# Key terms of four heads in four 32-column groups, spread by two transfers through memory, with the stage borders reordered

## The edit

The key terms of four heads are made by four matmuls of one group, each with bq broadcast to 32 columns only and its result in 32 of the 128 partitions. ScalarE copies the group once, to a staging tile; one transfer writes one row per head to memory, a second one reads the four rows back to all 128 partitions, into a buffer `BQ` of its own, from which DVE adds. There are eight groups instead of sixteen pairs. In `tile0` the group is made at the end of the tiles with p = 1; in the last tile it is made earlier, and `ac` of the last head later. At the border before attention in layer 1 the second half of the first scores comes after the two `vw`; DVE's loop over the pairs of layer 1 is unrolled, with the `fc_low` casts spread over it.

```diff
+        bq_stage = sb("bq_stage", [P, CK])
-        AC = sb("AC", [P, DC + 1, B, H, S2])
+        AC = sb("AC", [P, DC, B, H, S2])
+        BQ = sb("BQ", [P, H, B, S2])
-        bqk_bank = [bank6[:, :], bank4[:, :]]
+        bqk_bank = [bank6[:, 0:CK], bank4[:, 0:CK], s_banks[:, 1, 0:CK]]
 # SyncE
+            def key_term(k):
+                sp.wait_ge(bqk_out, k + 1)
+                sp.dma_start(key_terms, bq_stage[0:P:CT, :]).then_inc(bq_kept, 16)
+            def key_term_to_all(k, at):
+                sp.wait_ge(bq_kept, 16 * (k + 1))
+                sp.dma_start(BQ[:, bass.ds(at, SLOTS)].rearrange("p h b t -> p (h b t)"),
+                             key_terms.rearrange("(a h) t -> a (h t)", a=1).to_broadcast([P, SLOTS * CK])).then_inc(bq_in, 16)
...
+            with sp.Fori(1, H // SLOTS) as r:
+                head_round(r)
+                key_term(r - 1)
+                key_term_to_all(r - 1, SLOTS * (r - 1))
+            key_term(H // SLOTS - 1)
+            key_term_to_all(H // SLOTS - 1, H - SLOTS)
+            head_round(H // SLOTS)
...
                 query_out(h)
                 if h + 2 < LAYERS * H:
                     keys_values(h + 2)
+                if h % SLOTS == 1:
+                    key_term(h // SLOTS - 1)
+                elif h % SLOTS == 2:
+                    key_term_to_all(h // SLOTS - 1, h - 2 - SLOTS - H)
+            key_term(LAYERS * H // SLOTS - 1)
+            key_term_to_all(LAYERS * H // SLOTS - 1, H - SLOTS)
 # ScalarE
-            def bqk_copy(k, hh, layer=0):
-                act.wait_ge(bqk_mm, k + 1)
-                nc.scalar.copy(AC[:, DC, :, hh, :], bqk_bank[layer].rearrange("p (h b t) -> p b h t", h=2, b=B))\
-                    .then_inc(bqk_out, 1)
+            def bqk_copy(group, layer=0):
+                act.wait_ge(bqk_mm, group + 1)
+                if some(group):
+                    act.wait_ge(bq_in, 16 * group)
+                nc.scalar.copy(bq_stage[:], bqk_bank[layer]).then_inc(bqk_out, 1)
...
                 vo0_copy(i)
-                bqk_copy(i, bass.ds(h1, 2))
+                if p and next_tile:
+                    bqk_copy(b)
...
+            bqk_copy(LAYERS * B - 1, 1)
             first_exp(1)
 # VectorE
-                        AC[:, DC, bass.ds(b, 1)].rearrange("p a h t -> p (a h) t"), ALU.add).then_inc(sx_done, 1)
+                        BQ[:, :, bass.ds(b, 1), :].rearrange("p h a t -> p h (a t)"), ALU.add).then_inc(sx_done, 1)
...
-                dve.wait_ge(bqk_out, (layer + 1) * HP)
+                dve.wait_ge(bq_in, 16 * SLOTS * (layer + 1))
...
-            fc_low(0)
-            fc_low(1)
-            normal_ahead(1)
-            pair1(HP + 1, 1, 2)
-            fc_low(2)
-            fc_low(3)
-            with dve.Fori(SLOTS + 1, LAYERS * SLOTS - 1) as r:
-                for k in range(2):
-                    pair1(2 * r + k, 2 * r + k - HP, 2 * k)
+            pair1(HP + 1, 1, 2)
+            normal_ahead(1)
+            fc_low(0)
+            for k in range(HP + 2, LAYERS * HP - 2):
+                pair1(k, k - HP, 2 * (k % 2))
+                if k < HP + 5:
+                    fc_low(k - HP - 1)
 # TensorE
-            def bqk(k, h, w, layer=0):
-                pe.wait_ge(headcols, k + 1)
-                if some(k):
-                    pe.wait_ge(bqk_out, k)
-                if layer == 0:
-                    pe.wait_ge(ac_out, h + 2)
-                for j in range(2):
-                    last = mm(bqk_ps(layer, w + j), bq_now[:, w + j:w + j + 1].to_broadcast([P, P]), kT[:, w + j], skip_group_check=True)
+            def bqk(group, layer=0):
+                pe.wait_ge(headcols, 2 * group + 2)
+                pe.wait_ge(kT_out, SLOTS * group + SLOTS)
+                if some(group):
+                    pe.wait_ge(bqk_out, group)
+                if layer == 0:
+                    pe.wait_ge(ac_out, SLOTS * group + SLOTS)
+                for j in range(SLOTS):
+                    last = mm(bqk_bank[layer][CT * j:CT * j + CT], bq_now[:, j:j + 1].to_broadcast([P, CT]), kT[:, j],
+                              skip_group_check=True)
                 last.then_inc(bqk_mm, 1)
...
                 turn0(i, p, 1)
-                pe.wait_ge(bqk_out, i)
+                if not next_tile:
+                    bqk(b, 2)
+                elif some(b):
+                    pe.wait_ge(bqk_out, b)
                 ac(h1, w1)
...
-                ac(h2, w2)
-                if not next_tile:
+                if next_tile:
+                    ac(h2, w2)
+                else:
                     first_scores(0, 0)
                 turn0(i, p, 3)
                 if next_tile:
                     vw(h2, w2)
+                else:
+                    ac(h2, w2)
...
-                bqk(i, h1, w1)
+                elif p:
+                    bqk(b)
...
-                first_scores(layer, 1)
                 if layer == 0:
+                    first_scores(layer, 1)
                     turn_back0(TILES - 1)
                 for j in range(2):
+                    if layer and j:
+                        pe.wait_ge(half_sx, 2)
                     vw(heads - 2 + j, SLOTS - 2 + j, 1 if layer else 2)
+                if layer:
+                    first_scores(layer, 1)
...
+                if group is not None and not ahead:
+                    bqk(group, 1)
                 ac(h, w, 1)
...
-                bqk(k, h, w, 1)
+                if ahead:
+                    bqk(group, 1)
```

More of the change, by code:

```diff
@@ L233, in vw_ps @@
             return vw_bank[layer][w % 2].rearrange("p (b d) -> p b d", b=2)
-        def bqk_ps(layer, w):
-            return bqk_bank[layer][:, w % 2 * CK:w % 2 * CK + CK]
         sx_ps = s_banks[:, 0:2, :]
@@ L281, in build @@
         headcols = sem("headcols")
+        bq_kept, bq_in = sem("bq_kept"), sem("bq_in")
+        key_terms = nc.dram_tensor("key_terms", (SLOTS, CK), F32).ap()
         vw_mm, vw_even_out, vw_odd_out = (sem(n) for n in ("vw_mm", "vw_even_out", "vw_odd_out"))
@@ L337, in _, with head_round @@
             sp.dma_start(hcols[:, H:, :], heads_d[H:, :, W_BV:].rearrange("h p c -> p h c")).then_inc(hcols2_in, 16)
-            with sp.Fori(1, H // SLOTS + 1) as r:
+            def key_term(k):
[5 more added lines that the diff above has]
+                             key_terms.rearrange("(a h) t -> a (h t)", a=1).to_broadcast([P, SLOTS * CK])).then_inc(bq_in, 16)
+            def head_round(r):
                 for w in range(SLOTS):
@@ L438, in gamma_beta, with head_columns @@
                                    ALU.add).then_inc(x1_done, 1)
-            def head_columns(k, w):
-                if not (isinstance(k, int) and k < 2):
-                    pool.wait_ge(bqk_mm, k - 1)
+            def head_columns(k, w, group):
+                if some(group):
+                    pool.wait_ge(bqk_mm, group)
                 pool.tensor_tensor(bq_now[:, w:w + 2].unsqueeze(2), hcols[:, bass.ds(2 * k, 2), C_BQ:C_BQ + 1],
@@ L451, in pair0 @@
                     if not (first and p == 0):
-                        head_columns(i, 2 * p)
+                        head_columns(i, 2 * p, b)
                     if p == 0:
@@ L488, in _ @@
             columns_of(0, FIRST_COLS, 0)
-            head_columns(0, 0)
+            head_columns(0, 0, 0)
             pool.wait_ge(v0_out, 2)
@@ L502, in _ @@
             for k in range(2):
-                head_columns(HP + k, 2 * k)
+                head_columns(HP + k, 2 * k, B)
             pool.wait_ge(m_done, HALF)
@@ L516, in _ @@
                 for k in range(2):
-                    head_columns(2 * r + k, 2 * k)
+                    head_columns(2 * r + k, 2 * k, r)
             pool.wait_ge(out_bias_done, 2)
@@ L649, in tile0 @@
                 pT0_copy(i, 1)
+                if not next_tile:
+                    bqk_copy(b, 2)
                 exp0(i, p, 1)
@@ L659, in tile0 @@
                     vw_odd(h1, hp, w1)
-                else:
-                    ac_copy(h2, bass.ds(h2, 1), w2)
                 pT0_copy(i, 3)
+                ac_copy(h2, bass.ds(h2, 1), w2)
                 if next_tile:
-                    ac_copy(h2, bass.ds(h2, 1), w2)
                     vw_odd(h2, hp, w2)
@@ L697, in _ @@
             vo0_copy(0)
-            bqk_copy(0, bass.ds(0, 2))
             exp0(1, 1, 0)
@@ L777, in _, with pair1 @@
             attention(0)
-            def pair1(k, at, w, last=False, high=None):
+            def pair1(k, at, w, last=False, high=None, group=None):
                 h, hp = 2 * k, bass.ds(at, 1)
                 after = (w + 2) % SLOTS
+                if group is not None and not last:
+                    bqk_copy(group, 1)
                 ac_copy(h, bass.ds(2 * at, 1), w, 1)
@@ L794, in pair1 @@
                     high(h + SLOTS + 1, w + 1)
-                bqk_copy(k, bass.ds(2 * at, 2), 1)
                 if last:
@@ L811, in _ @@
                 for k in range(2):
```

(33 more changed lines are left out.)

## The computation

```python
B, Q, S2 = 4, 256, 64                       # batches, tokens, keys
D, H, K, F = 256, 16, 128, 1024
qh = (layer_norm(x) @ wq + bq).reshape(B, Q, H, K)
kh = (ctx @ wk + bk).reshape(B, S2, H, K)
logits = einsum('bqhk,bthk->bhqt', qh, kh) / sqrt(K)
# = (layer_norm(x) @ (wq kh^T) + bq . kh) / sqrt(K)     bq . kh is the key term, the same for every query
weights = softmax(logits with one more key, bias_k)
x = x + (weights @ vh).reshape(B, Q, H * K) @ wo + bo
```

## Baseline

| what | value |
|---|---|
| time, median of 3 runs | 379.06 us (378.80 to 379.28) |
| profiled execution: its own time, its span | 378.74 us, 376.9 us |
| busy over the span: PE, DVE, ACT, POOL | 363.7 (96%), 273.9 (73%), 193.0 (51%), 82.4 us (22%) |
| chain of waits that ended last | PE 77%, DVE 11%, ACT 4%, issue 3%, DMA 2% |
| transfer of 128 KB to memory (`out_dram<-X`), issue to landing | 1.9 us |
| transfer of 512 KB from memory (`ring`), issue to landing | 3.5 us |
| one row of memory to all partitions, 128 KB (`rows`), issue to landing | 9.2 us |

### Profiler output for the unedited kernel

The page is one execution under the profiler, slowest core; times in us unless marked ns, Lnnn a source line. Parts: engine busy times, 40 slices in busy tenths (PEclk is TensorE's granted clock), DMA queues, the critical chain, the costliest instruction groups (busy, mean ns, idle before and its releaser), DMA issues.

```text
span 376.9 us, 6490 instructions
## 1 busy us (share of the span) xinstructions
PE 363.7 (96%) x2164; PEld 288.0 (76%) x2164; DVE 273.9 (73%) x443; ACT 193.0 (51%) x360; POOL 82.4 (22%) x154
## 2 busy tenths in 40 slices
PE   7899999999999999999999999999999999999996
PEld 6678888888887666666688999986666676779896
DVE  1695976976879797989983784538888999484451
ACT  2456667667667433333357676755233436545220
POOL 1040404414315205122110200000111133616000
PEclk9999999999999999999999999999999999999999
DMA  7980321321312032300002374410000000000001
GB/s 227 348 215 25 111 77 40 111 57 54 112 49 64 2 112 68 158 0 0 0 15 70 85 200 139 135 30 0 0 3 0 0 0 3 0 0 30 28 2 56
DMA packets 18264, 24.74 MB, mean 66 GB/s; under 512 B 5953, under 2 KB 14785, under 8 KB 17857
## 3 DMA queue, kind: packets, MB, share of 16 engines
q1 hardware_dynamic: 17152, 24.12, 20.7%
q10 hardware_dynamic: 1088, 0.31, 0.4%
HBM read 23.38 MB, written 1.05 MB: 65 GB/s over the span
## 4 chain that ended last, share of the span: by engine, by line
PE 77%; DVE 11%; ACT 4%; issue 3%; DMA 2%; POOL 2%; ACTq 0%; DVEq 0%; POOLq 0%
PE bank L1280 29%; PE s_banks L1280 23%; PE bank L1348 4%; PE s_banks L1285 4%; PE s_banks L1287 3%; PE s_banks L1286 3%; PE bank L1596 3%; PE bank L1286 2%; PE bank L1287 2%; PE bank L1285 2%; DMA xT<-in_xT_dram 2%; DVE mx L1092 2%; DVE sx L1088 2%; DVE sm L1099 1%; ACT pxm L715 1%
## 5 line engine op out<-in xcount | busy, mean ns | idle before, releaser
L1280 PE MATMUL bank<-VW,pT 128*128 128x256 f32 (+1 forms) x256 | 59.5, 384 | 2.0 <-ACT pT L721 1.2
L1280 PE MATMUL s_banks<-AC,hT 128*128 (+1 forms) x124 | 56.1, 593 | 0.5 <-issue 0.5
L1280 PEld LDWEIGHTS bank<-VW,pT 128*128 128x128 f32 x256 | 47.3, 190 | 11.3 <-issue 2.7
L721 ACT COPY pT<-bank 128x512 f32<-128x512 f32 x32 | 17.5, 588 | 59.7 <-PE bank L1596 59.6
L1280 PEld LDWEIGHTS s_banks<-AC,hT 128*128 128x128 f32 x124 | 23.2, 190 | 23.1 <-issue 22.4
L413 POOL TENSOR_TENSOR ve<-mv,eps 128x1 f32<-128x1 f32 x20 | 4.7, 235 | 160.1 <-DVE mv L858 160.1
L1280 PE MATMUL s_banks<-ctxT,ring 128*128 128x256 f32 x144 | 34.4, 379 | 0.0
L1280 PE MATMUL bank<-ring,vT 128*128 128x256 f32 x128 | 32.7, 380 | 0.0
L975 DVE COPY VW<-bank 64x512 f32<-64x512 f32 (+1 forms) x32 | 21.8, 683 | 12.7 <-PE bank L1280 12.2
L1280 PEld LDWEIGHTS s_banks<-ctxT,ring 128*128 128x128 f32 x144 | 26.7, 190 | 3.3
L627 ACT COPY VW<-bank 64x512 f32 (+1 forms) x32 | 18.6, 582 | 20.3 <-PE bank L1280 20.2
(11 more groups left out here) (163 smaller groups left out, 825.6 us busy)
## 6 DMA issues: line engine op xcount, KB each, us to landing
ring<-in_heads_dram SPq DMA_DIRECT2D x20, 512.0 KB, 3.5
ring<-in_heads_dram SPq DMA_DIRECT2D x24, 256.0 KB, 2.9
fc<-in_fc_dram SPq DMA_DIRECT2D x2, 1024.0 KB, 6.3
X<-in_x_tok_dram SPq DMA_DIRECT2D x1, 1024.0 KB, 10.9
out_dram<-X SPq DMA_DIRECT2D x8, 128.0 KB, 1.9
xT<-in_xT_dram SPq DMA_DIRECT2D x1, 768.0 KB, 12.0
w<-in_w_dram SPq DMA_DIRECT2D x2, 320.0 KB, 5.9
rows<-in_rows_dram SPq DMA_DIRECT2D x4, 128.0 KB, 9.2
```

Source lines behind the costliest of these rows:

```text
L1280: return nc.tensor.matmul(out, lhsT, rhs, start=(k == 0), stop=(k == n - 1), **kw)
```

## Measured

The kernel now needs 1.6% less time.

The changed kernel takes 372.98 us (median of 4 runs, 372.83 to 373.32); the kernel before, run beside it, 379.14 us. The ratio is 0.9843, with a 95% interval of 0.9831 to 0.9855: 6.2 us less. Forecast were 370.7 us, 8.4 us less, in a range of 367.8 to 374.5.

What follows compares the result with a forecast made beforehand. TensorE was taken to bound both head-preparing stages. Gains of 3.4 us (tiles with p = 0), 4.5 us (layer 1) and some 0.5 us (borders) sum to 8.4 us, giving 370.7 us, range 367.8 to 374.5.

Steps and rivals of the forecast that it cites:

- The mechanism: In both head-preparing stages TensorE bounds; four 32-column matmuls run side by side, sixteen pairs' 14 us become 5 us, gross gain 9.
- What fails to arrive in the tiles with p = 1: Layer 0, end of tiles with p = 1: a group's saving, about 0.3 us, becomes a wait of PE for exp.
- four times 0.86: Layer 0, tiles with p = 0: each loses its pair of key terms altogether and gains in full, 3.4 us.
- 0.6 us for a group: Each group of eight 32-column records: 0.54 us of columns plus shape change, about 0.6 us; eight groups 5 us.
- 0.1 us for changing shape: Around each group of 32-column matmuls: an estimated 0.1 us on TensorE for changing shape, within the group's price.
- the forecast's terms: Layer 1: eight pairs of 0.86 us go and four groups of about 0.6 come, 6.9 less 2.4, 4.5 us.
- 0.5 us from filled waits: At the borders: the change may give some 0.5 us by filling PE's waits.
- a last round trip of key terms through memory that just fits: Last border: copy 0.6 us, transfers of 1.9 and about 3 us just fit some 5 us before DVE's add.

## Review

### Why the prediction came out 2.3 us too low

**The mechanism held.** The forecast was that TensorE bounds both stages that prepare heads, that four matmuls in 32-column groups run side by side, and that the time falls by what leaves TensorE's path. The key terms' busy time fell from 17.2 to 5.0 us. With the four matmuls of a group put into the same 32 columns, all else as changed, the kernel took 381.38 us, 8.5 us more than the changed one by the ratios to the kernel before, and more than the kernel before itself. The main cause of the 6.2 us is that the four matmuls run at once: without that there is no gain. From such a group's start to the next matmul it is 1.82 us one after another and 0.54 side by side, and the 1.28 us between are six of eight records at 0.215 us. The Trainium skill's page TensorEngine Tiling (Array Packing), section Overview, gives up to four times for a dimension of 32; the trace agrees.

**What fails to arrive in the tiles with p = 1 was seen.** The forecast said that in these tiles exp ends just as the transposes that need it start, so that the saving there becomes a wait. A step from one tile's scores to the next's with such an end in it took 13.78 us before and 13.77 after, with new waits of 0.3 to 0.5 us on exp.

**The step that failed first: "four times 0.86" for the tiles with p = 0.** Three of them gave 0.86 us each (in the loop, steps of 15.25 us became 14.39). The fourth, the last tile with p = 0, gave 0.06 (from the scores of the next tile to the transposes that need their exp 9.74 us became 9.68): it has no query product for a next batch, 1.9 us of PE work, so exp binds there too: it waits 1.22 us for DVE's subtract, and PE 0.62 us for exp. The layer 0 sum is 2.6 us, not 3.4. The waits on exp hang on the order of DVE's program: with the moments and the normal put behind the softmax the four of them vanished, but DVE then stood waiting for GpSimd and PE waited 5.6 us for the attention output instead, and the kernel took 378.26 us (375.97 us in the one run whose clock stayed full); with the normal alone moved the steps fell by 0.2 us each, and the time, 372.75 us, can't be told from 372.98.

**The term that was too small: 0.6 us for a group.** In layer 1, where a group stands between full-array matmuls, two pairs of heads went from 14.35 to 13.44 us, and two old pairs were 1.73, so the group costs 0.82 us. The steps around it show 0.76: 0.09 us more than usual in front of it, 0.57 from its start to the next matmul, and 0.10 more in the four records that begin there. The other 0.06 us came with a wait of TensorE for a DVE result. With one key column in place of 256 in these groups 0.44 of the 0.82 us stayed, 0.36 by the same steps, so what the forecast put at 0.1 us for changing shape, an estimate that no row bore out, is 0.3 to 0.4, the loads and starts of the eight records included. In layer 0 the group takes 0.54 us from its start to the next matmul. It stands behind other 32-column matmuls there, and the way back from them was paid before the change as well: the old pair took 0.97 us to the next matmul there and 0.86 in layer 1. The Trainium skill's page TensorEngine Tiling (Array Packing) says, under Key Properties, that changing the tiling mode drains the engine; the trace agrees so far as 0.36 us stay with hardly any columns. The loop of layer 1, six pairs against three groups, gave 2.79 us, where the forecast's terms make 3.36.

**The borders.** Forecast were 0.5 us from filled waits and a last round trip of key terms through memory that just fits. By its own terms it didn't: a copy of 0.6, a write of 1.9 and a read of about 3 us are 5.5 us, set against some 5 us between the last group and DVE's add. The border behind layer 0 took 0.2 us back. In layer 1 the round trip doesn't fit by 0.6 us: the scores end at 255.05 us, DVE adds at 255.67, and with an add that doesn't wait for it the kernel took 372.31 us. There the copy took 0.4 us, the read to all partitions 3.8 us from issue to landing, and 1.6 us lay between the issue of the write and that of the read. The new order at that border, the second half of the first scores behind the two `vw`, is worth 1.06 us: with the old one the kernel took 373.82 us. From the first add of layer 1 to the end the lead grew only from 4.90 to some 5.5 us, although two old pairs (1.73 us) went there for one group and PE no longer waits for ScalarE; there the chain that ended last goes through the two transfers and then DVE's softmax, and PE waits 0.33 us for DVE's copy of `VW`.

Layer 0 is short by 0.8 us, the loop of layer 1 by 0.6; the rest of the 2.3 us, about 1 us, lies at the two borders and their groups. How that rest divides among them was not isolated, and what DVE's unrolled loop gives or costs was not timed by itself.

### What to carry to other kernels

A matmul whose output is one row per head wastes the array when that row is broadcast by the stationary operand: four such rows in four column groups cost a quarter of the columns, if the spread to all partitions can be left to transfers with slack. Price a shape change on its own (here 0.3 to 0.4 us there and back) and put the odd shape next to others of the same shape. Ask of each tile of a loop separately, the peeled last ones too, which chain stands right behind TensorE: work taken away ahead of a just-in-time wait is worth nothing.

### What the runs showed of the hardware

Leaving the full-array shape for one group of eight 32-column records and coming back takes some 0.36 us with a single column in each (0.09 in front, 0.17 from its start to the next matmul, 0.10 in the records behind), nearly as much as 255 columns add (0.38 us). The round trip through memory, from the end of ScalarE's copy to DVE's add at the border, took 5.4 us (250.25 to 255.67), of which 3.8 are the read of 4 KB to all 128 partitions. In the kernel with the moments and the normal behind the softmax TensorE stood for 2.82 us, went on at 119.96 us, and from 122 to 124.5 us had a granted clock of 0.50; from 125 us on it was full again.
